# Moving attention weights between partition blocks with four DMAs a step instead of sixteen, with k in another order, and another order of first loads and casts

### What is the reference?

```python
x = hidden_states                                   # (2, 1024, 512)
q, k, v = heads(x @ Wq.T), heads(x @ Wk.T), heads(x @ Wv.T)   # 32 q heads, 8 kv heads, D = 128
q = q * cos + rotate_half(q) * sin
k = k * cos + rotate_half(k) * sin
scores = q @ k.T / sqrt(128)
scores = where(abs(i - j) < 128, -inf, scores)
x = layernorm(x + (softmax(scores) @ v) @ Wo.T)
base = x @ W_base.T + b_base
weights = sparsemax(x @ W_router.T + b_router)      # 8 experts
h = x @ lora_A
out = layernorm(x + base + sum_e weights_e * (h_e @ lora_B_e))
```

### What does the change do?

A moved step has four DMAs in place of sixteen: each takes 32 source partitions with their four blocks and writes 128 partitions, in the order in which partition and block are walked, so row j and block b of the source land on partition 4j + b. The keys of a tile must then stand in another order on the columns of P: for a kv head both of whose steps are moved (n = 1 to 5) the high and low parts of k are written in that order, from a strided source, and the matmuls read runs of 32 as before; for n = 0 and n = 6 k is stored in the plain order, and the matmuls of their one moved step read it at a stride of four elements. The edge masks follow. The load of wq's first half is issued ahead of the first tables; the first rotary sum goes from VectorE to GpSimd; VectorE multiplies by the first two tables ahead of the first low part of k; the first of the three rotary multiplications no longer waits for the sum before it; ScalarE casts the last weights of step 0 (the second half of wo) ahead of two normalisations of P.

```diff
+        def in_blocks(n):
+            return all(has_moved(s) for s in range(n * I, (n + 1) * I))
+        def keys_in_order(n, columns):
+            return columns.rearrange("p (t j b) -> p t b j", j=BLOCK, b=BLOCKS) if in_blocks(n) else columns
+        def as_written(n, columns):
+            return columns.rearrange("p (t b j) -> p t b j", j=BLOCK, b=BLOCKS) if in_blocks(n) else columns
...
-                    sp.wait_ge(moved, 16 * BLOCKS * BLOCKS * moved_until(s))
+                    sp.wait_ge(moved, 16 * BLOCKS * moved_until(s))
...
-                for a, b in itertools.product(range(BLOCKS), repeat=2):
-                    rows, to = slice(a * BLOCK, (a + 1) * BLOCK), slice(b * BLOCK, (b + 1) * BLOCK)
-                    sp.dma_start(landing(s)[to, a], by_block(s)[rows, b]).then_inc(moved, 16)
+                for a in range(BLOCKS):
+                    rows = slice(a * BLOCK, (a + 1) * BLOCK)
+                    sp.dma_start(landing(s)[:, a].rearrange("p h n -> p (h n)"),
+                                 by_block(s)[rows].rearrange("j b h n -> j b (h n)")).then_inc(moved, 16)
...
             load_x(5)
+            load(2)
             load_tables(0)
-            load(2)
             load(3)
...
@@ gpsimd
-                    nc.gpsimd.tensor_tensor(k_lo[dst], src, k_hi[dst].bitcast(F32), ALU.subtract)\
+                    nc.gpsimd.tensor_tensor(as_written(n, k_lo[dst]), keys_in_order(n, src),
+                                            as_written(n, k_hi[dst].bitcast(F32)), ALU.subtract)\
...
             split(*split_order[2])
+            rotated(0)
             split(*split_order[3])
...
-                    edge = p_flat[:, (i * 2 + e) * P:(i * 2 + e + 1) * P].rearrange("p (b r) -> p b r", b=BLOCKS)
+                    edge = p_flat[:, (i * 2 + e) * P:(i * 2 + e + 1) * P].rearrange("p (r b) -> p b r", b=BLOCKS)
...
@@ tensor, scores
-                    keys_hi, keys_lo = (k[:, n % 2, cut].rearrange("p (t b r) -> p b t r", t=TV, r=BLOCK)
-                                        for k in (k_hi, k_lo))
+                    order = "p (t b j) -> p b t j" if in_blocks(n) else "p (t j b) -> p b t j"
+                    keys_hi, keys_lo = (k[:, n % 2, cut].rearrange(order, j=BLOCK, b=BLOCKS) for k in (k_hi, k_lo))
...
@@ scalar, qk_high
-                    nc.scalar.copy(k_hi[:, n % 2, half * BANK:(half + 1) * BANK], src).then_inc(qk_hi_done, 1)
+                    nc.scalar.copy(as_written(n, k_hi[:, n % 2, half * BANK:(half + 1) * BANK]), keys_in_order(n, src))\
+                        .then_inc(qk_hi_done, 1)
...
@@ scalar, first_step
                 exp(1, 3)
+                for w in todo:
+                    split_high(*w)
                 norm(1, 2)
                 norm(1, 3)
                 o_high(0)
-                for w in todo:
-                    split_high(*w)
...
@@ vector, times_tables
-                if r:
-
-                    dve.wait_ge(rope_sum, r)
...
                 nc.vector.tensor_tensor(to_cos, bank, cos, ALU.mult).then_inc(rope_cos, 1)
+                if r:
+
+                    dve.wait_ge(rope_sum, r)
...
@@ vector, start
             dve.wait_ge(tables_in[0], 32)
-            rope(0)
+            times_tables(0)
             v_low(1)
+            dve.wait_ge(tables_in[1], 32)
+            times_tables(1)
             qk_low(0)
-            dve.wait_ge(tables_in[1], 32)
-            rope(1)
+            rotated(1)
             rope(2)
```

More of the change, by code:

```diff
@@ L567, in masks_by_key @@
                 for t in (0, TV - 1):
-                    to = mask_by_key(s)[:, t * P:(t + 1) * P].rearrange("p (b r) -> p b r", b=BLOCKS)
+                    to = mask_by_key(s)[:, t * P:(t + 1) * P].rearrange("p (r b) -> p b r", b=BLOCKS)
                     nc.gpsimd.tensor_scalar(to, mask_edge(s % I, t), 1.0, 1.0, ALU.mult, ALU.mult)\
@@ L1119, in moved_high @@
                 m = moved_tile(s, t)
-                act.wait_ge(moved, 16 * BLOCKS * BLOCKS * (moved_until(s) + 1))
+                act.wait_ge(moved, 16 * BLOCKS * (moved_until(s) + 1))
                 if m >= TV:
@@ L1409, in qk_low @@
                     dst = (slice(None), n % 2, slice(half * BANK, (half + 1) * BANK))
-                    nc.vector.tensor_tensor(k_lo[dst], src, k_hi[dst].bitcast(F32), ALU.subtract)\
+                    nc.vector.tensor_tensor(as_written(n, k_lo[dst]), keys_in_order(n, src),
+                                            as_written(n, k_hi[dst].bitcast(F32)), ALU.subtract)\
                         .then_inc(qk_split, 1)
```

### What did one profiled run look like?

The page is one execution under the profiler, slowest core; times in us unless marked ns, Lnnn a source line. Parts: engine busy times, 40 slices in busy tenths (PEclk is TensorE's granted clock), DMA queues, the critical chain, the costliest instruction groups (busy, mean ns, idle before and its releaser), DMA issues.

```text
span 402.5 us, 6129 instructions; the slowest of 8 cores (398.0 to 402.5 us)
## 1 busy us (share of the span) xinstructions
PE 382.0 (95%) x2111; PEld 327.0 (81%) x2111; DVE 316.6 (79%) x571; ACT 266.3 (66%) x424; POOL 275.5 (68%) x240
## 2 busy tenths in 40 slices
PE   8869999798999999999999999999999979999995
PEld 3868888587898889788988889889888778887895
DVE  2679897769898979797988979897988884875644
ACT  3443857655968778785968686777978494676321
POOL 2071737656887979876888978667978889377800
PEclk9989999899999999999999999999999989999999
DMA  7961122582737382836465564626364741030001
GB/s 146 295 204 60 57 62 70 148 217 70 208 100 194 101 210 74 214 90 161 128 156 159 154 187 109 163 86 157 143 151 139 199 115 57 22 101 5 2 0 54
DMA packets 19167, 49.96 MB, mean 124 GB/s; under 512 B 4416, under 2 KB 4928, under 8 KB 19136
## 3 DMA queue, kind: packets, MB, share of 16 engines
q1 hardware_dynamic: 19136, 49.57, 45.6%
HBM read 27.01 MB, written 0.52 MB: 68 GB/s over the span
## 4 chain that ended last, share of the span: by engine, by line
PE 43%; SPq 17%; DVE 10%; DMA 8%; ACT 8%; POOL 8%; issue 5%; ACTq 0%; DVEq 0%
SPq L419 17%; DMA p<-p 4%; PE ps_s L650 4%; PE ps_s L652 4%; PE ps_s L651 4%; DVE p L1455 3%; ACT pM_hi L1127 3%; POOL p_lo L515 3%; PE ps_r L650 3%; PE ps_r L652 3%; PE ps_r L651 3%; DMA stage<-in_wq 2%; PE ps_t L755 2%; PE ps_o L797 2%; PE ps_m L819 2%
## 5 line engine op out<-in xcount | busy, mean ns | idle before, releaser
L515 POOL TENSOR_TENSOR p_lo<-p,pM_hi 128x512 fp32r<-128x512 f32 x48 | 66.6, 1406 | 20.7 <-ACT pM_hi L1127 20.7
L1104 ACT ACTIVATE p<-p,neg_max 128x896 f32<-128x896 f32 x64 | 66.9, 1045 | 14.4 <-DVE neg_max L1440 13.1
L1437 DVE CUSTOM_DVE_ANT_0 p<-ps_s,mask 128x896 f32<-128x896 f32 x48 | 52.1, 1086 | 8.0 <-PE ps_s L652 7.6
L1127 ACT CAST pM_hi<-p 128x512 fp32r<-128x512 f32 x84 | 47.6, 614 | 14.4 <-DMA p<-p 14.3
L1110 ACT ACTIVATE p<-p,row_inv 128x896 f32<-128x896 f32 x52 | 52.6, 1037 | 1.1 <-DVE row_inv L1445 1.1
L1455 DVE STREAM_TRANSPOSE p<-p 128x896 f32<-128x896 f32 x48 | 51.8, 1093 | 1.6 <-ACT p L1110 1.5
L650 PE MATMUL ps_s<-k_hi,q_hi 128*128 128x448 f32 (+2 forms) x128 | 48.9, 382 | 1.6 <-POOL q_lo L504 1.2
L652 PE MATMUL ps_s<-k_hi,q_lo 128*128 128x448 f32 (+2 forms) x128 | 47.4, 370 | 0.0
L651 PE MATMUL ps_s<-k_lo,q_hi 128*128 128x448 f32 (+2 forms) x128 | 47.4, 370 | 0.0
L491 POOL TENSOR_TENSOR rope_a<-rope_a,rope_s 128x512 f32<-128x512 f32 x26 | 35.5, 1363 | 14.2 <-DVE rope_s L1391 14.1
L1459 DVE TENSOR_TENSOR p_lo<-p,pM_hi 128x512 fp32r<-128x512 f32 x36 | 43.3, 1204 | 1.8 <-ACT pM_hi L1127 1.8
(11 more groups left out here) (300 smaller groups left out, 1141.2 us busy)
## 6 DMA issues: line engine op xcount, KB each, us to landing
p<-p SPq DMA_DIRECT2D x192, 112.0 KB, 2.3
stage<-in_wq SPq DMA_DIRECT2D x18, 512.0 KB, 3.9
stage<-in_wo SPq DMA_DIRECT2D x16, 512.0 KB, 3.6
stage<-in_wk SPq DMA_DIRECT2D x8, 256.0 KB, 3.0
stage<-in_wv SPq DMA_DIRECT2D x4, 512.0 KB, 3.6
p<-in_xT SPq DMA_DIRECT2D x4, 256.0 KB, 6.2
p<-in_xT SPq DMA_DIRECT2D x2, 512.0 KB, 9.1
stage<-in_wv SPq DMA_DIRECT2D x2, 256.0 KB, 7.7
```

The source lines that it names most:

```text
L515: nc.gpsimd.tensor_tensor(raw_tile(s, t, p_lo), raw_tile(s, t), high_tile(t).bitcast(F32), ALU.subtract).then_inc(pM_split, 1)
L1104: nc.scalar.activation(row(s, h), row(s, h), ACT.Exp, bias=neg_max[:, s % 2, h:h + 1], scale=SCALE, accum_out=row_sum[:, s % 2, h:h + 1]). ...
L1127: nc.scalar.copy(high_tile(t), raw_tile(s, t)).then_inc(pM_hi_done, 1)
L1437: nc.vector.tensor_tensor_reduce(row(s, h), *tiles, 1.0, MASKED, ALU.add, ALU.max, row_max[:, j, h:h + 1]).then_inc(masked, 1)
```

### What were the times without the change?

| | |
|---|---|
| time, median of 3 runs | 403.37 us (402.8 to 403.65) |
| profiled execution | 404.26 us; span 402.5 us on the slowest core (398.0 to 402.5) |
| PE (TensorE) busy | 382.0 us, 95% |
| DVE (VectorE) busy | 316.6 us, 79% |
| ACT (ScalarE) busy | 266.3 us, 66% |
| POOL (GpSimd) busy | 275.5 us, 68% |
| DMA | 49.96 MB, 45.6% of 16 engines' span on the hardware queue |
| chain that ended last | PE 43%, SyncE's issues (SPq) of L419 17%, DVE 10%, DMA 8%, ACT 8%, POOL 8% |

### What was predicted before the run?

The prediction took TensorE to bound the kernel between 98 and 319 us; gains of 1.0 + 2 + 1.8 + 1.2 + 1 = 7.0 us gave 396.4 us, between 391.5 and 401.5.

### What happened to the run time?

New time over old: 1.0222, so slower.

The changed kernel took 413.1 us (412.97 and 413.3) where the kernel before took 403.65 us in the same comparison (402.8 to 404.94): ratio 1.0222, 95% interval 1.019 to 1.0254, so 9 us slower.

A forecast was written before the change was run, and what follows sets the result against it.

The forecast's parts named there:

- the strided read: Scores of steps 1 and 12 reading k at a stride: if 48 matmuls double, 10 us, giving 406.5 us; 0.11 slower overall.
- The 7.0 us of gains: Whole kernel: the sum 1.0 + 2 + 1.8 + 1.2 + 1 us, giving 396.4 us.
- 3.0 us from the moves: TensorE's gain from faster moves of P: 1.0 us in step 1, perhaps 2 us of short waits over twelve steps.
- 4.0 us from the start: Start and step 1: 1.8 us from wo_lo's wait, 1.2 us from the clock, 1 us from first loads.
- Sizes of the moves: Each move of P: four 448 KB issues end in about 7 us instead of 12.5, freeing ScalarE's casts 5 us earlier.
- The 1.0 us wait for p_lo: TensorE's wait in step 1, counted as a 1.0 us gain from faster moves.
- Strided casts of k "off the path": Casts of k: strided sources may slow them, but they are off the path; no size given.
- First loads and casts of step 0: wq loaded ahead of 512 KB of tables, second wo cast ahead of two normalisations: shorter waits for wq_lo and wo_lo.
- 1.8 us from the wait for wo_lo: Step 1: the second wo cast goes earlier, so wo_lo is ready for the matmuls and the 1.8 us wait goes.
- 1 us from the loads: Start: wq loaded earlier shrinks the 3.1 us wait for wq_lo, but tables come later; counted as 1 us.
- The clock term: First moved step: most of the 1.7 us lost to TensorE's low granted clock goes; 1.2 us in the sum.
- the middle: Between 98 and 319 us TensorE is the bound; faster moves win only what is left of small waits.

### Why was the prediction wrong?

The prediction was 396.4 us, from 391.5 to 401.5, faster with a chance of 0.84; the kernel took 413.1 us, 9 us more than before (ratio 1.0222).

**The step that failed: the strided read stood at nothing in the sum, and it is the main cause.** In two of the sixteen steps, 1 and 12, the score matmuls read k at a stride of four float32 elements instead of runs of 32. The prediction named this as the strongest way to the other side, at 10 us if a strided read doubled 48 matmuls of 0.205 us, but put 0 for it in its sum and a chance of 0.11 on slower, with no row for or against it. The starts of these matmuls are 0.405 us apart where they had been 0.205. That makes 48 x 0.2 = 9.6 us of TensorE, which is busy for 95% of the span. With only this read put into the kernel before it took 413.32 us, ratio 1.022; with only this read taken out of the changed kernel it took 404.7 us, ratio 1.0005 (in both P's columns of these two steps meet other keys of the same tile, so the result is wrong while the instructions are the same). Of the 9.6 us, 8.3 us reached the last step in the profiled executions, and 8.9 us the time by the ratio. The Trainium skill, SBUF — State Buffer, in the section Door 1: The DMA port swizzle, says that an SBUF line has 16 bytes, that full bandwidth wants at least two hits in a line, and that each access that crosses to a new line pays. The trace agrees with that: four float32 elements are 16 bytes, so every element is in a new line, and the matmul takes 2.0 times as long. The same note counts 4 fp32 as how far one can stride for free; at just this stride the read was not free, so here the measurement decides. Only this one stride was run, so it is shown that the stride costs, and not that the lines are why.

**The 7.0 us of gains did not come either.** Even with the strided read the prediction would have had 406.2 us (it says 406.5; 396.4 + 9.8 is 406.2). The rest is its gains: 3.0 us from the moves became a loss of 2.3 us with the casts, and 4.0 us from the start became 1.7 us. 396.4 + 8.9 + 5.3 + 2.3 = 412.9 us, so these three account for the miss.

**Sizes of the moves: wrong.** The prediction took a move of P from 12.5 to about 7 us by scaling from a 512 KB load of weights that lands in 3.6 us. It did not get shorter: 12.5 us from first issue to first cast (79.19 to 91.68 us) where the same move had taken 11.8 (76.33 to 88.15), and 12.4 against 12.5 us from first issue to last landing in the median over all moves and cores. The issues were not what it waited for: the four keep their queue for 6.7 us, and each lands after 7.7 us. The merged DMAs still move the same packets, 6144 of 3584 bytes a core. By the packet records of all eight cores, a packet of 3584 bytes from SBUF to SBUF took 240 to 242 ns with sixteen DMAs, and 271 to 281 ns with four, where a packet of 4096 bytes from HBM took 201 to 215 ns: the load was the wrong row to scale from. Why the packets of the four are slower is not shown. Two rows of windows of the kernel before already showed the difference (us, then busy PE, PEld, DVE, ACT, POOL, PEclk, DMA share, GB/s); the load of wq is in the first, moves alone in the last:

```profile
78.00:80.00 2.00, 1.70 (x5) 0.94 (x4) 0.31 (x2) 1.83 (x4) 2.00 (x2) 0.50 1.00 342
...
84.00:86.00 2.00, 2.00 (x15) 1.89 (x14) 1.91 (x3) 0.02 (x1) 0.13 (x1) 1.00 0.77 181
```

At 181 GB/s and an engine share of 0.77, a move's 1.8 MB can't end in 7 us even with the engines full (181 / 0.77 = 235 GB/s, 7.8 us for the bytes alone). The chain of waits, with 17% in these issues, had pointed at them, but it names what was last in each step, and with a quarter of the issues the move was as long. The 1.0 us wait for p_lo that was to go stood at 1.2 us in the changed kernel. With the four DMAs alone in the kernel before, all scores and casts of k in runs, it took 405.99 us, ratio 1.0038: not 3 us faster but 1.5 us slower. That loss goes with moves that are 0.7 us longer in steps 2 to 5 (12.5 against 11.8 us) and not in later ones; why only there is not shown. The Trainium skill, SBUF — State Buffer, in the same section, says that DMA bandwidth goes by how many of 16 SBUF ports the partitions reach, and that partitions 32 apart can share a port. No run here varies the 32 source partitions of a DMA (only the destination's went from 32 to 128), so it is not shown that this is why the moves stay slow.

**Strided casts of k "off the path": wrong at the start.** The casts of k to its high part went from 0.62 to 1.13 us on ScalarE, and those to the low part from 1.30 to 1.57 us on GpSimd. With only these casts put into the kernel before it took 406.25 us, ratio 1.0033, so 1.3 us more. By the start of one cast in each step (of the step's output, on ScalarE), in one execution, all of it arises in steps 0 and 1; from step 2 on they were indeed off the path. The Trainium skill, GPSIMD Engine Reference, in the section Performance pitfalls for Q7 kernels, gives 50% more per element for reads at more than 8 bytes of step, in kernels that run on GpSimd's own cores; the measured 21% (1.57 against 1.30 us) is of an operation with one such operand of two.

**First loads and casts of step 0: right in sign, too large in size.** The prediction had 1.8 us from the wait for wo_lo, 1.2 us from the clock and 1 us from the loads, 4.0 us together. With only the new order of loads, rotary sums and the last cast in the kernel before it took 402.37 us, ratio 0.9958, so 1.7 us. The wait for wo_lo went on all eight cores, but a wait of 1.0 to 1.4 us for the first moved tile, which three cores had before, then stood behind it on all eight. The wait for wq_lo fell by 0.8 us in the mean of the cores (3.1 to 0.2 us on core 0). The clock term was read on one core: on core 0 of the kernel before the granted clock was 0.81 from 25 to 34 us and 0.83 from 76 to 86 us, after waits of 3.1 and 1.8 us, but core 7 of the same execution waited 1.6 and 1.8 us at these places and had:

```profile
25.00:34.00 9.00, 8.81 (x66) 8.26 (x65) 8.38 (x13) 2.35 (x4) 4.20 (x9) 1.00 0.36 119
...
76.00:86.00 10.00, 9.41 (x54) 8.50 (x55) 5.90 (x12) 5.20 (x9) 5.57 (x5) 1.00 1.00 240
```

From 25 to 34 us core 0 alone was below 1.00. From 76 to 86 us three of the eight cores were, 0, 2 and 4 (0.83, 0.66 and 0.90), though all eight had waited 1.8 us for wo_lo. In the profiled execution of the new start no core was below 1.00 from 18 to 98 us, and core 0 went from 402.5 to 397.2 us; but the time is that of the slowest core, which was then core 7 at 401.6 us, with 0.81 from 0 to 18 us. So in these two executions the clock came back on the cores that had lost it, and the slowest core gained only 0.9 us.

**Right:** that TensorE bounds the middle, where the prediction expected little from the moves. From step 4 to step 10 the distance of the changed kernel to the one before stays between 3.8 and 4.5 us.

The sum that the runs give: +2.2% for the strided read, +0.38% and +0.33% for the DMAs and the casts (+0.57% with both in one kernel), -0.42% for the start. All but the first are small, and the interval of each leaves out 1. The product 1.022 x 1.0057 x 0.9958 is 1.0235, within the interval of the measured 1.0222.

### What carries over to other kernels?

When data are laid out anew to make a transfer cheaper, follow every reader of the layout, and price first the one on the engine that bounds the kernel: here two steps out of sixteen, left in the old layout, cost 8.9 us, more than the 7.0 us that all the rest was hoped to bring. Scale a transfer only from one of the same kind, and ask whether issues or packets are what it waits for before merging issues. Take a cost from the granted clock only after looking at it on several cores.

### What did the runs show of the hardware?

- A float32r matmul of 448 columns whose moving operand has a step of 16 bytes in SBUF takes 0.405 us instead of 0.205; ScalarE's cast of 128x512 from such a source 1.13 instead of 0.62 us; GpSimd's subtraction with one such operand 1.57 instead of 1.30 us.
- Four SBUF-to-SBUF DMAs of 448 KB took as long from first issue to last landing (12.4 us in the median) as sixteen of 112 KB (12.5 us), with as many packets of the same 3584 bytes, but slower ones (271 to 281 against 240 to 242 ns in the mean of a core), and the four issues kept SyncE's queue for 6.7 us.
- After a wait of 1.8 us at the same place of the program the granted clock fell on three of eight cores (0.83, 0.66 and 0.90 from 76 to 86 us) and not on the other five.
